# Two of eight key projections moved ahead of the cross attention's scores, around the first layer norm's transposes

## The chip, the cores and the metric

The kernel runs on one core of one Trainium2 chip. The metric is the device time of one execution in microseconds (us); the time before is the median of three runs. Four engines compute here: TensorE (PE, whose weight loads are listed apart as PEld), VectorE (DVE), ScalarE (ACT) and GpSimd (POOL). SyncE (SP) and POOL issue the transfers.

## What is computed

Three small attention layers run first; then six decoder layers work on 8 batches of 112 tokens of width 256, with a context of 375 rows of width 128 for each batch. The decoder layers are nearly the whole time. Cut to what matters, one of them is:

```python
def step(t, p):
    tn = _ln(t, norm_g, norm_b)
    t = _mha(tn, tn, skv, sq, sow, sob, tgt_mask) + t      # self attention, 16 heads of 64
    tn = _ln(t, norm_g, norm_b)
    t = _mha(src, tn, ckv, cq, cow, cob, src_mask) + t     # cross attention over the 375 context rows
    tn = _ln(t, pg, pb)
    return t + (jax.nn.relu(tn @ w1 + b1) @ w2 + b2), None

def _mha(s, t, kv_w, q_w, o_w, o_b, mask):
    k, v = jnp.split(s @ kv_w, 2, axis=-1); q = t @ q_w    # then 16 heads
    scores = jnp.where(mask == 0, -1e9, q @ k.T * D ** -0.5)
    return softmax(scores) @ v @ o_w + o_b
```

## The kernel before, in words

The 8 batches are taken as 4 pairs. The main loop (`for l`, `for p`) runs 6 layers x 4 pairs = 24 iterations, all alike, each on the 224 tokens of a pair. Each engine has a program of its own, written out by hand; they meet only in semaphores. PSUM is used as eight banks with names (proj0, proj1, score0, score1, tr0, tr1, sum0, sum1). `fill` (line 621) makes PE wait until the bank's last content has been taken out (`taken`), and `filled` makes the engine that takes it out wait until PE is ready (`ready`). ACT takes out proj0, DVE takes out proj1, and each does so in its program's order.

The iteration is skewed: while the cross attention of one pair runs, PE also makes the next pair's self attention queries, keys and values. In order, PE's part of an iteration is

- the first quarter of the next values (line 898; `values` at line 801 makes one 112x512 chunk out of six matmuls), the self attention's output `out_rows` (line 902, into sum1 and proj1), then chunks 2 and 1 of the values (line 903, into proj0 and proj1);
- the transposes of the layer norm that follows (`normed`, line 906, into sum0; they wait until DVE has written the normed tokens, line 1284), and chunk 3 of the values (line 907, into proj1);
- eight query projections of the cross attention with c_q (into sum0 and sum1, line 913), between them the products with c_kT (line 924), which ACT and DVE take out in two parts (qc_high, qc_low);
- the cross scores: 28 steps t (line 932), each three matmuls into score0 or score1 (line 947). Score t waits until DVE has taken the maxima of score t - 2 (line 944). After the scores of certain steps PE makes one of the eight key chunks of the next pair (`KEY_STEPS`, line 948; two products over 128 rows, four matmul instructions, into proj0 for even chunks and proj1 for odd ones), in later steps one of eight query chunks (`QUERY_STEPS`), and from step 11 on the products of probabilities and context (`SUM_STEPS`, line 966);
- the rest of the cross attention, the feed-forward part, and the next pair's self attention.

In step t of the scores DVE takes the maxima (line 1559), a reciprocal of step t - 1 (line 1568), the transposes of the probabilities of step t - 3 (line 1577), and, where an odd key chunk was made, copies it out (`keys`, line 1431). ACT makes the exponentials (line 1043) and copies out the even key chunks (line 1137); POOL multiplies by the reciprocals (line 602).

The weights of the keys, w_k, are loaded once per layer by SP (line 372), behind the last query chunk of a layer's third pair. The counters `QC`, `Q_END` and `MAIN` tell the engines how many fills of a bank lie ahead.

Of the kernel before, what the change touches and what calls it, by code (L numbers as in the profile page):

```python
# [38 lines left out]
def attention_layers(nc, x, ctx_nat, ctx_tr, self_mask, ctx_mask, front, dec, out):  # L39
# [23 lines left out]
    V2 = HDIM // 512  # L63
# [15 lines left out]
    SELF_MASKED = -1.0e30  # L79
    HALF = HC // 2  # L80
    SA_OUT = 0
    QC = {"proj0": V2, "proj1": 1 + V2, "tr0": 0, "tr1": 0}
    QC_SETS = (("proj0", "proj1"), ("tr0", "tr1"))
    QC_FILLS = HALF // 2
    Q_END = 1 + V2 + QC_FILLS + HC
# [19 lines left out]


    DUOS = SG // 2
    KEY_STEPS = {t: c for c, t in enumerate((1, 2, 3, 4, 6, 7, 9, 10))}
    QUERY_STEPS = {t: c for c, t in enumerate((14, 16, 17, 19, 21, 23, NT, NT + 2))}
    SUM_STEPS = {HT * m + t: (m, i) for m in range(HALVES - 1) for i, t in enumerate((11, 13, 15))}  # L110
    SUM_STEPS.update({NT + 4 + i: (HALVES - 1, i) for i in range(PIECES)})
# [55 lines left out]
    with scope:  # L167
# [453 lines left out]
        def _(pe):  # L621
# [262 lines left out]
            for l in range(L):  # L884
                for p in range(PAIRS):
# [4 lines left out]
                    def weights(name):  # L890
                        pe.wait_ge(loaded[name], (l + 1) * 16)
# [10 lines left out]
                    out_rows(at, [oT[:, c, :] for c in range(HC)], [w_o[:, c, :] for c in range(HC)], slots=OUT_SLOTS)  # L902
                    values(at, (2, 1))


                    normed(at, 0, "sum0")
                    values(at, (3,))
                    weights("c_q")
                    emptied(at, "sum0")
                    weights("c_kT")  # L910
# [21 lines left out]
                    for t in range(END):  # L932
                        if t < NT:
                            b, tile = t // TB, slice(t % TB * P, (t % TB + 1) * P)
                            if b == 0:

                                before, last = (t * P - 1) // S // G, ((t + 1) * P - 1) // S // G
                                if t == 0 or last > before:
                                    for name in QC_SETS[last % 2]:
                                        pe.wait_ge(taken[name], at.emptied(name, fills[name] - QC_FILLS + last // 2 + 1))  # L940
                            if t < 2:
                                pe.wait_ge(negmax_ready, at.base("negmax"))
                            else:
                                pe.wait_ge(negmax_ready, at.at("negmax", t - 1))

                            high, low = (a[:, b, tile] for a in (qc_high, qc_low))
                            project(at, f"score{t % 2}", [high, high, low], [ctx_parts[:, n, b, :] for n in (0, 1, 0)])
                        if t in KEY_STEPS:
                            c = KEY_STEPS[t]
                            if c == 0:  # L950
                                pe.wait_ge(loaded["w_k"], (next_layer + 1) * 16)
                            projected(at, f"proj{c % 2}", w_k, tnT_next_full, c)
                        if t in QUERY_STEPS:
                            c = QUERY_STEPS[t]
                            if c == 0:
                                pe.wait_ge(loaded["w_q"], (it + 1) * 16)
                            projected_in_parts(at, f"proj{c % 2}", w_vq_parts, tnT_next_high, tnT_next_low, c)
                        if t in SUM_STEPS:
                            m, piece = SUM_STEPS[t]
                            if piece == 0:  # L960
                                pe.wait_ge(turned, at.at("turned", HT * (m + 1)))
                                sum_banks = [fill(at, name) for name in SUM_BANKS]
                            for j in range(piece * (KB // PIECES), (piece + 1) * (KB // PIECES)):
                                for g, (name, bank) in enumerate(zip(SUM_BANKS, sum_banks)):
                                    keys_of = slice(g * R, g * R + KEYS[j])
                                    ins = pe.matmul(bank[:, 0:HT * R], ctx4[keys_of, m // (HALVES // NB), j, :],  # L966
                                                    pT[keys_of, m % 2, :, j * R:(j + 1) * R],
                                                    start=j == 0, stop=j == KB - 1)
                                    if j == KB - 1:
                                        done(ins, name)  # L970
                        if t == SCORE_0:
                            for i in range(2):
                                pe.wait_ge(taken[f"proj{i}"], at.emptied(f"proj{i}", at.n[f"proj{i}"] - 1 + i))
                            self_scores(at, 0)
# [52 lines left out]
        def _(act):  # L1027
# [148 lines left out]
            for l in range(L):  # L1176
                for p in range(PAIRS):
                    at = Place(MAIN_LOOP, l * PAIRS + p)

                    values(at, 0)  # L1180
                    values(at, 1)
                    normed(at, tnT, norm, "sum0")
                    def upper_part(c):

                        name = QC_SETS[c // 2 % 2][c % 2]
                        act.wait_ge(ready[name], at.at(name, QC[name] + c // 4 + 1))
                        first = c // 2 * G + c % 2
                        copy(heads(qc_high, first), banks[name][:, 0:2 * T2].rearrange("p (n b s) -> p n b s", n=2, b=NB))\
                            .then_inc(high_ready, 1)

                    for n in range(0, HC + 2, 2):
                        if n < HC:
                            bank = filled(at, "sum0")
                            copy(qcaT[:, n, :], bank[:, 0:T2]).then_inc(taken["sum0"], 1)
                        if n >= 2:
                            upper_part(n - 2)
                            upper_part(n - 1)
                    at.n["proj0"] += QC_FILLS
                    at.n["tr0"] = QC_FILLS
                    def contexts(m):  # L1200
                        for g, name in ((0, "sum0"), (2, "tr0")):
                            bank = filled(at, name)
                            copy(context_rows(m, g), bank[:, 0:HT * R].rearrange("p (t q) -> p t q", q=R)).then_inc(taken[name], 1)

                    for t in range(NT):
                        row = prob[:, t % PROBS, 0:S2]
                        softmax_row(at, t, row, row, -1.0, G * SG + t)
                        if KEY_STEPS.get(t, 1) % 2 == 0:
                            keys(at, KEY_STEPS[t])
                        if QUERY_STEPS.get(t, 1) % 2 == 0:  # L1210
                            queries(at, QUERY_STEPS[t])
                        if t in TAKE_STEPS:
                            contexts(TAKE_STEPS[t])
                    queries(at, HC - 2)
                    contexts(2)
                    self_exponentials(at, 0)
                    contexts(3)
                    chunk(at, oT[:, 0:2, :].rearrange("p c t -> p (c t)"), 2 * T2)
                    self_exponentials(at, 1)
                    chunk(at, oT[:, 4:6, :].rearrange("p c t -> p (c t)"), 2 * T2)  # L1220
                    self_exponentials(at, 2)
                    self_exponentials(at, 3)
                    self_probabilities(at, 0)
                    attended(at, 0)
                    act.wait_ge(loaded["small"], (l + 1) * (16 * SMALL))
                    normed(at, tnT, pre, "proj0")
                    self_probabilities(at, 2)
                    for c in range(0, FC, 2):
                        if c < FC // 2:
                            self_exponentials(at, 4, range(c, c + 2))  # L1230
                        chunk(at, hT[:, c, :], T2, ACT.Relu, bias=f_b1[:, c:c + 1])
                        if c < FC // 2:
                            self_exponentials(at, 5, range(c, c + 2))
                        else:
                            self_exponentials(at, 6, range(c - FC // 2, c - FC // 2 + 2))
                    self_exponentials(at, 7)
                    self_probabilities(at, 4)
                    normed(at, tnT_next_full, norm, "proj0", True)
                    self_probabilities(at, 6)
                    attended(at, 2)  # L1240
                    assert at.n["proj0"] == MAIN["proj0"] and at.n["tr0"] == MAIN["tr0"] and at.n["sum0"] == MAIN["sum0"]
# [3 lines left out]
        def _(dve):  # L1245
# [256 lines left out]
            for l in range(L):  # L1502
                for p in range(PAIRS):
# [23 lines left out]
                    normed(at, tw)  # L1527
                    values(at, 0)
                    values(at, 1)
                    new_smask(it + 1)  # L1530
                    def lower_part(c):

# [141 lines left out]
```

## Time and profile before

| | us |
|---|---|
| median of three runs | 2946.46 |
| lowest and highest of them | 2946.38, 2948.57 |
| the profiled execution | 2949.26 |
| its span, first to last instruction | 2947.4 |
| one iteration of the main loop, from 308.60 to 418.80 | 110.2 |

The profiled execution is 1.86 us longer than its span and 2.80 us above the median of the runs. Engines are idle and busy within one iteration at different places, so the shares of the whole say little on one stage; the iteration that is read here closely is the sixth, whose layer norm transposes start at 860.20 us. In the timelines, a row is a group of like instructions: its start, its length, the engine, the line, the operation, output and inputs, how many, and in brackets the time for which the engine had been idle and what ended that. A matmul's length runs to the end of its result, so the next one starts before it ends.

### The profile page before, as it was taken

Reading aid. Unit: us, or ns where it says so; the run is one execution under the profiler, and the core shown is the slowest. Engines: PE = TensorE matmul, PEld = TensorE weight load, DVE = VectorE, ACT = ScalarE, POOL = GpSimd, SP = SyncE. Lnnn points to the kernel's source line nnn. Section 1 sums busy time; section 2 is a strip of 40 time slices with the busy share of each in tenths; the row PEclk is TensorE's granted clock in tenths of the full one; section 3 lists DMA queues with packets and bytes.
Section 4 is the critical chain, followed back from the end, with each engine's and each line's share of the span. In section 5 each row is a group of like instructions: output and inputs, shape, how many; then the busy total and the mean of one; then the engine's idle time right before and its main releaser. Section 6 shows DMA issues by size and latency. Waiting matters only on the chain.

```text
span 2947.4 us, 63938 instructions
## 1 busy us (share of the span) xinstructions
PE 2802.5 (95%) x24232; PEld 2340.4 (79%) x24232; DVE 1705.6 (58%) x6436; ACT 1304.4 (44%) x4273; POOL 1082.8 (37%) x1265
## 2 busy tenths in 40 slices
PE   6767999999999999999999999999999999999999
PEld 4545888888888888888888888888888888888887
DVE  2344656656656656656656655655655655655655
ACT  2223445445444444444444444444444444444444
POOL 2552333433433433433433333333333333333333
PEclk9978999999999999999999999999999999999999
DMA  6645022133222133222133222133222133222120
GB/s 202 241 185 189 32 83 58 35 112 98 67 81 58 40 107 99 74 73 57 49 98 99 82 65 58 56 91 99 88 59 58 62 85 101 88 57 57 59 57 14
DMA packets 148055, 248.56 MB, mean 84 GB/s; under 512 B 16733, under 2 KB 122790, under 8 KB 141478
## 3 DMA queue, kind: packets, MB, share of 16 engines
q1 hardware_dynamic: 140838, 143.79, 18.0%
q0 software_dynamic: 6912, 100.67, 9.4%
q8 instruction: 195, 3.19, 0.5%
q14 instruction: 110, 0.90, 0.1%
HBM read 218.35 MB, written 26.08 MB: 83 GB/s over the span
## 4 chain that ended last, share of the span: by engine, by line
PE 84%; DVE 5%; DMA 3%; POOL 2%; issue 2%; SPq 2%; ACT 1%; DVEq 0%; POOLq 0%; ACTq 0%
PE proj L645 18%; PE sum L966 16%; PE score L645 13%; PE proj L665 9%; PE sum L665 9%; PE sum L645 6%; PE proj L987 3%; PE score L819 2%; PE sum L843 2%; PE proj L924 2%; PE tr L830 1%; PE tr L924 1%; POOL rstd L522 1%; PE tr L966 1%; PE proj L637 1%
## 5 line engine op out<-in xcount | busy, mean ns | idle before, releaser
L602 POOL TENSOR_TENSOR prob<-prob,rtotal 128x375 f32<-128x375 f32 x672 | 543.4, 811 | 685.7 <-DVE rtotal L1568 684.7
L1043 ACT ACTIVATE prob<-prob,negmax 128x375 f32<-128x375 f32 (+1 forms) x686 | 417.7, 609 | 444.0 <-DVE negmax L1559 414.1
L966 PE MATMUL sum<-pT,ctx 32*128 32x224 f32 (+1 forms) x4608 | 500.6, 358 | 15.1 <-DVE qcT L1551 15.1
L966 PE MATMUL tr<-pT,ctx 32*128 32x224 f32 (+1 forms) x4608 | 500.7, 358 | 0.0
L966 PEld LDWEIGHTS sum<-pT,ctx 32*128 32x128 f32 (+1 forms) x4608 | 417.9, 185 | 68.3 <-issue 62.8
L1559 DVE CUSTOM_DVE_ANT_0 prob<-score,cbias 128x375 f32<-128x375 f32 x672 | 357.1, 531 | 186.3 <-PE score L645 180.4
L966 PEld LDWEIGHTS tr<-pT,ctx 32*128 32x128 f32 (+1 forms) x4608 | 417.0, 185 | 0.0
L645 PE MATMUL score<-ctx_parts,qc_high 128*128 128x376 f32 x1344 | 390.9, 372 | 0.0
L1577 DVE STREAM_TRANSPOSE pT<-prob 128x384 f32<-128x384 f32 x672 | 372.6, 558 | 0.0
L564 POOL TENSOR_TENSOR prob<-prob,rtotal 112x448 f32<-112x448 f32 x200 | 186.4, 932 | 452.3 <-DVE rtotal L1426 452.3
L1122 ACT ACTIVATE prob<-prob,negmax 112x112 f32<-112x112 f32 x800 | 298.8, 377 | 85.5 <-DVE negmax L1444 85.5
L645 PEld LDWEIGHTS score<-ctx_parts,qc_high 128*128 128x128 f32 x1344 | 222.0, 189 | 59.3 <-issue 57.2
L645 PE MATMUL score<-ctx_parts,qc_low 128*128 128x376 f32 x672 | 224.8, 335 | 0.0
L1444 DVE CUSTOM_DVE_ANT_0 prob<-score,sbias 112x112 f32<-112x112 f32 x800 | 167.3, 270 | 35.4 <-PE score L819 34.9
L645 PE MATMUL proj<-pT,w_k 128*128 128x224 f32 x768 | 176.4, 352 | 0.0
L645 PE MATMUL proj<-tnT,f 128*128 128x224 f32 x768 | 165.1, 363 | 11.0 <-ACT tnT L1104 11.0
L1129 ACT ACTIVATE v<-proj 112x512 f32<-112x512 f32 x50 | 29.9, 598 | 322.2 <-PE proj L645 322.2
L645 PE MATMUL sum<-tnT,c_q 128*128 128x224 f32 x768 | 162.0, 359 | 0.0
L645 PEld LDWEIGHTS proj<-tnT,f 128*128 128x128 f32 x768 | 135.6, 189 | 26.7 <-issue 15.5
L645 PEld LDWEIGHTS sum<-tnT,c_q 128*128 128x128 f32 x768 | 138.6, 189 | 18.4 <-issue 13.3
L1122 ACT ACTIVATION_READ_ACCUMULATOR prob<-prob,negmax 112x1 f32 x800 | 151.4, 189 | 0.0
L645 PEld LDWEIGHTS proj<-pT,w_k 128*128 128x128 f32 x768 | 140.1, 189 | 1.1
(241 smaller groups left out, 5090.4 us busy)
## 6 DMA issues: line engine op xcount, KB each, us to landing
w_vq_parts<-sa_v_parts POOLq DMA_DIRECT2D x24, 2048.0 KB, 9.1
w_vq_parts<-sa_q_parts POOLq DMA_DIRECT2D x24, 2048.0 KB, 8.5
ctx<-ctx SPq DMA_DIRECT2D x192, 176.0 KB
sa_q_parts<-w_vq_parts SPq DMA_DIRECT2D x12, 1024.0 KB, 5.7
sa_v_parts<-w_vq_parts SPq DMA_DIRECT2D x12, 1024.0 KB, 5.2
f<-ff_w SPq DMA_DIRECT2D x12, 1024.0 KB, 8.4
cmask<-ctx_mask SPq DMA_DIRECT2D x24, 375.0 KB, 4.3
w_k<-sa_kv SPq DMA_DIRECT2D x6, 1024.0 KB, 5.5
```

What stands on the lines that cost most here:

```text
L564: pool.tensor_tensor(pr, pr, rtotal[0:S, G * g:G * g + G].unsqueeze(2).broadcast_to([S, G, S]), ALU.mult)\
L602: pool.tensor_tensor(row, row, rtotal[:, G * SG + i:G * SG + i + 1].broadcast_to([P, S2]), ALU.mult).then_inc(prob_ready, 1)
L645: ins = pe.matmul(bank[0:w.shape[1], 0:m.shape[1]], w, m, start=k == 0, stop=k == len(weights) - 1)
L665: ins = pe.matmul(bank[0:S, col:col + E], a, w, start=k == 0, stop=k == len(terms) - 1)
L924: ins = pe.matmul(bank[:, i * T2:(i + 1) * T2], c_kT[rows, c + i, :], qcaT[rows, c + i, :], start=True, stop=True)
L966: ins = pe.matmul(bank[:, 0:HT * R], ctx4[keys_of, m // (HALVES // NB), j, :], pT[keys_of, m % 2, :, j * R:(j + 1) * R], start=j == 0, sto ...
L987: ins = pe.matmul(bank[n * D:(n + 1) * D, c % 2 * T2:(c % 2 + 1) * T2], c_v[:, h * D:(h + 1) * D], cT[:, :, h * S:(h + 1) * S], start=True ...
L1043: act.activation(o, i, ACT.Exp, bias=negmax[0:rows, col:col + 1], scale=scale, accum_out=total[0:rows, col:col + 1]).then_inc(exp_ready, 1)
L1122: ins = act.activation(row, row, ACT.Exp, bias=negmax[0:S, col:col + 1], scale=-1.0, accum_out=total[0:S, col:col + 1])
L1444: ins = dve.tensor_tensor_reduce(out=prob[0:S, k % PROBS, h * S:(h + 1) * S], in0=banks[name][0:S, h * S:(h + 1) * S], in1=sbias[:, g // G ...
L1559: dve.tensor_tensor_reduce(out=prob[:, t % PROBS, 0:S2], in0=banks[name][:, 0:S2], in1=cbias[:, t // TB, :], scale=-SCALE, scalar=3.4e38, ...
L1577: dve.transpose(pT[:, m % 2, i % HT, :], prob[:, i % PROBS, 0:S2B]).then_inc(turned, 1)
```

## The change

`EARLY_KEYS = 2`: key chunks 0 and 1 leave the score steps. PE makes chunk 0 (into proj0) behind value chunks 2 and 1, ahead of the transposes, and chunk 1 (into proj1) right behind value chunk 3, ahead of the c_q projections. The wait for w_k moves with chunk 0. The six chunks that stay are made in steps 1, 2, 4, 6, 8, 10 and not in eight steps 1, 2, 3, 4, 6, 7, 9, 10. ACT copies chunk 0 out behind its value chunks, ahead of its work on the transposes; DVE copies chunk 1 out behind its value chunks, ahead of the new mask. `QC` counts one more fill of proj0 and proj1.

```diff
-    QC = {"proj0": V2, "proj1": 1 + V2, "tr0": 0, "tr1": 0}
+    EARLY_KEYS = 2
+    QC = {"proj0": V2 + EARLY_KEYS // 2, "proj1": 1 + V2 + EARLY_KEYS // 2, "tr0": 0, "tr1": 0}
...
-    KEY_STEPS = {t: c for c, t in enumerate((1, 2, 3, 4, 6, 7, 9, 10))}
+    KEY_STEPS = {t: c for c, t in enumerate((1, 2, 4, 6, 8, 10), EARLY_KEYS)}
...
                     values(at, (2, 1))
 
+                    pe.wait_ge(loaded["w_k"], (next_layer + 1) * 16)
+                    c = 0
+                    projected(at, f"proj{c % 2}", w_k, tnT_next_full, c)
 
                     normed(at, 0, "sum0")
                     values(at, (3,))
+                    c = 1
+                    projected(at, f"proj{c % 2}", w_k, tnT_next_full, c)
                     weights("c_q")
...
                             c = KEY_STEPS[t]
-                            if c == 0:
-                                pe.wait_ge(loaded["w_k"], (next_layer + 1) * 16)
                             projected(at, f"proj{c % 2}", w_k, tnT_next_full, c)
...
                     values(at, 0)
                     values(at, 1)
+                    keys(at, 0)
                     normed(at, tnT, norm, "sum0")
...
                     values(at, 0)
                     values(at, 1)
+                    keys(at, 1)
                     new_smask(it + 1)
```

The last two hunks are ACT's program (line 1180) and DVE's (line 1528).

## Rows read from the trace of the kernel before

**Rows 1.** Page, chain that ended last: share of the span by engine.

```profile
PE 84%; DVE 5%; DMA 3%; POOL 2%; issue 2%; SPq 2%; ACT 1%; DVEq 0%; POOLq 0%; ACTq 0%
```

**Rows 2.** Stretches: length, busy PE, PEld, DVE, ACT, POOL (instructions), PE clock, DMA.

```profile
308.60:418.80 110.20, 108.20 (x968) 91.21 (x968) 66.34 (x257) 51.17 (x168) 40.59 (x49) 1.00 0.20 58
872.46:885.00 12.54, 12.54 (x70) 12.02 (x68) 12.31 (x47) 9.25 (x28) 7.22 (x9) 1.00 0.00 1
```

**Rows 3.** What PE waited for: us in total, times, longest.

```profile
PE sum L966 <- DVE qcT L1551: 15.1, 25, 0.6
...
PE sum L637 <- DVE qcT L1284: 10.6, 24, 0.8
```

**Rows 4.** Chain in order of time: a key chunk, then a score.

```profile
879.36 0.76 PE proj L645 x4
880.11 0.52 PE score L645 x3
```

**Rows 5.** Timeline of PE around the layer norm's transposes, sixth iteration.

```profile
859.14 0.63 PE L645 MATMUL proj<-w_vq_parts,tnT_next_low 128*112 128x512 f32 x2
860.20 0.60 PE L637 MATMUL sum<-ident,qcT 112*128 112x112 f32 x4 [0.44 <-DVE qcT L1284]
860.80 1.19 PE L645 MATMUL proj<-w_vq_parts,tnT_next_high 128*112 128x512 f32 x4
861.83 0.62 PE L645 MATMUL proj<-w_vq_parts,tnT_next_low 128*112 128x512 f32 x2
862.29 3.19 PE L645 MATMUL sum<-tnT,c_q 128*128 128x224 f32 x16
```

**Rows 6.** Timelines of DVE, then of ACT, same stretch.

```profile
860.06 0.68 DVE L1411 COPY v<-proj 112x512 f32<-112x512 f32 x1
862.49 0.69 DVE L1411 COPY v<-proj 112x512 f32<-112x512 f32 x1 [1.75 <-PE proj L645]
...
864.00 0.39 DVE L1542 COPY oT<-sum 128x224 f32<-128x224 f32 x1 [0.55 <-PE sum L645]
...
858.42 0.60 ACT L1129 ACTIVATE v<-proj 112x512 f32<-112x512 f32 x1 [7.70 <-PE proj L645]
860.84 0.97 ACT L1104 ACTIVATE tnT<-sum,norm 128x224 f32<-128x224 f32 x2 [1.83 <-PE sum L637]
```

**Rows 7.** Timeline of PE's weight loads, same stretch.

```profile
860.80 0.75 PEld L645 LDWEIGHTS proj<-w_vq_parts,tnT_next_high 128*112 128x112 f32 x4 [0.21 <-DVE v L1411]
```

**Rows 8.** Timeline of DVE in score steps 4, 7 and 8.

```profile
877.76 0.55 DVE L1559 CUSTOM_DVE_ANT_0 prob<-score,cbias 128x375 f32<-128x375 f32 x1 [0.16 <-PE score L645]
...
881.09 0.51 DVE L1559 CUSTOM_DVE_ANT_0 prob<-score,cbias 128x375 f32<-128x375 f32 x1
...
882.09 0.35 DVE L1411 COPY kT<-proj 128x224 f32<-128x224 f32 x1
882.36 0.53 DVE L1559 CUSTOM_DVE_ANT_0 prob<-score,cbias 128x375 f32<-128x375 f32 x1
```

**Rows 9.** Timeline of SP: load of the second layer's w_k.

```profile
586.83 0.39 SPq L372 DMA_DIRECT2D w_k<-sa_kv  x1
```

**Rows 10.** Timeline of PE from score 9 to the first probability products.

```profile
881.74 0.55 PE L645 MATMUL score<-ctx_parts,qc_high 128*128 128x376 f32 x2
...
883.06 0.58 PE L645 MATMUL score<-ctx_parts,qc_high 128*128 128x376 f32 x2
...
884.24 0.66 PE L645 MATMUL score<-ctx_parts,qc_high 128*128 128x376 f32 x2
...
885.00 0.46 PE L966 MATMUL sum<-pT,ctx 32*128 32x224 f32 x2
```

**Rows 11.** Timeline of DVE in score step 23 of the sixth iteration.

```profile
906.39 0.55 DVE L1559 CUSTOM_DVE_ANT_0 prob<-score,cbias 128x375 f32<-128x375 f32 x1 [1.33 <-PE score L645]
```

**Rows 12.** Stretches ahead of the main loop, columns as in rows 2.

```profile
245.00:251.00 6.00, 0.05 (x1) 0.08 (x2) 4.73 (x12) 0.00 (x0) 0.90 (x2) 0.71 0.27 76
251.00:256.00 5.00, 3.79 (x12) 3.22 (x13) 0.04 (x1) 1.32 (x3) 0.00 (x0) 0.50 1.04 388
```

## The prediction, made before the changed kernel ran

> **What bounds the kernel now.** I read the chain that ended last first: 84% of it is PE's [rows 1]. Then the main loop by stretches: of an iteration's 110.20 us PE is busy for 108.20, at a clock of 1.00 [rows 2]. So nearly each us that PE loses or gains ends up in the time, 24 times. What is left to win is in PE's waits, and two of them return in every iteration: 10.6 us in total ahead of the layer norm's transposes, where chunk 0 is to go, and 15.1 us ahead of probability products [rows 3]. The share of the whole hides one thing, which the stretch from score 0 to the first probability products shows: in its 12.54 us PE is busy all the time, but DVE too, for 12.31 us [rows 2]. Two engines share that bound. Work taken from PE alone shortens it only until DVE is the last.
>
> **Part 1, chunk 0 ahead of the transposes: no cost.** What is the price of a chunk? Its four matmuls take 0.76 us in the chain [rows 4]. Value matmuls follow each other every 0.23 us (two from 861.83 to 862.29), so PE is free behind value chunk 1 at 859.14 + 2 x 0.23 = 859.60, and the transposes start at 860.20 [rows 5]. The bank is free: ACT has emptied proj0 at 858.42 + 0.60 = 859.02 [rows 6]. Chunk 0 thus runs from 859.60 to 860.36, and the transposes come 0.16 later than now. That is covered. Behind the transposes PE waits 0.21 for DVE to copy value chunk 1 out of proj1 [rows 7]; without that wait it would go on at 860.59, so the transposes take 0.39. From 860.36 they end at 860.75, and value chunk 3 starts at 860.80 as now, because DVE's copy ends at 860.06 + 0.68 = 860.74 [rows 6] whatever PE does. If the cover were gone, up to 0.16 would count. ACT takes chunk 0 out before the transposes' result: a copy of 128x224 inside a gap of 1.83, in which it waits now [rows 6]. Its work on the transposes shifts by about 0.16 from 860.84, takes 0.97, and is needed only by c_q, which part 2 moves back to 864.11.
>
> **Part 2, chunk 1 behind value chunk 3: a new wait.** Both use proj1, one right behind the other. Chunk 1 can't start until DVE has copied value chunk 3 out, and that copy can't start until its last matmul is done: it runs from 862.49 to 863.18 [rows 6]. PE started 0.06 behind such a copy (860.74 to 860.80) [rows 5, 6], so chunk 1 starts at 863.24. A restart costs a little: the four value matmuls from 860.80 to 861.83 take 1.03, not 4 x 0.23 = 0.92 [rows 5], 0.11 more. Then 0.76 for the chunk: c_q starts at 863.24 + 0.11 + 0.76 = 864.11, where it starts now at 862.29 [rows 5]. **That is 1.82 us later**: 0.95 of wait, 0.11 of restart, 0.76 of work. Queued on DVE behind its new wait for chunk 1 are the mask and the copy that stands at 864.00, which moves along with c_q and waited 0.55 for PE [rows 6]; the chunk's copy of 0.35 [rows 8] fits there, as DVE can start it shortly behind 864.11 and c_q's second result comes at 864.00 + 1.82. On PE everything to the end of the iteration is queued behind the wait. On SP and POOL nothing moves: value chunk 3 is still the third fill of proj1, for which POOL's load of the query weights waits, and the last query chunk keeps its number. The wait for w_k comes earlier in the iteration, but that load is issued at 586.83 [rows 9], and the fourth iteration starts at 308.60 + 3 x 110.2 = 639.2, so a landing of 50 us would still be in time: nothing.
>
> In the timeline the weight load of value chunk 3 starts at 860.80 with its matmul, behind the same wait [rows 7]. The Trainium skill (TensorE: Matmul & The Clock Gate, Step-by-step: what each phase is for) says that weight loads are pulled ahead of matmuls still in flight. By that rule the restart's 0.11 would be saved, 2.6 us of the whole; the row speaks against it for a load that stands behind a wait.
>
> **Part 3, the score steps with six chunks.** Two chunks fewer are 2 x 0.76 = 1.52 us of PE's work. How much of it comes back is set by DVE. A step costs DVE 1.00 (881.09 to 882.09), and 0.27 more where a chunk is copied (882.09 to 882.36) [rows 8]. Steps 0 to 3 hardly change: chunks still follow scores 1 and 2, and DVE gets there late. At step 4 DVE now waits 0.16 for PE [rows 8]; without chunk 2 behind score 3 it doesn't, and starts at 877.76 - 0.16 = 877.60, or 0.08 earlier where it overlaps: 877.55. From there it never waits: steps 5 and 6 at 878.56 and 879.57 (1.01 each), a copy, step 7 at 880.85, step 8 at 881.86, now 882.36 [rows 8]. Score 10 waits for the maxima of step 8, as score 9 now waits for those of step 7: 881.74 behind 881.09, 0.65 [rows 8, 10]. So score 10 stands at 882.51, the chunk behind it and score 11 follow as they do now behind score 9 (881.74 to 883.06, 1.32), at 883.83, and the products 0.76 later (884.24 to 885.00), at 884.59, now 885.00 [rows 10]. Steps rounded the other way give 0.46. **So 0.41 to 0.46 comes back; I take 0.45.** The bound from rows 2 agrees: DVE's 0.23 of idle and the 0.27 of the one copy that it loses make 0.50 at most. The least is the copy alone, 0.27. From step 12 on PE sets the pace (DVE waits 1.33 for it in step 23 [rows 11]), and the earlier end is passed on.
>
> **Sum.** 1.82 - 0.45 = 1.37 us a pair, 24 times: 32.9 us. The profiled execution of 2949.26, its span of 2947.4 and 1.86 around it, would become 2982.2. It lies 2.8 above the median of the runs, so I predict 2946.46 + 32.9 = 2979.4 for the median. Bounds: part 2 from 1.71 (no restart) to 1.82, part 1 from 0 to 0.16, part 3 from 0.27 to 0.50. Together 1.21 to 1.71 a pair, 2975.5 to 2987.5.
>
> **Rivals.**
>
> The score steps give back all of it (same, within 0.2%, the other side of my forecast). If DVE's step could shrink, because its 1.00 is partly waiting, PE alone would set the stretch: of 12 x 0.52 + 8 x 0.76 = 12.32 [rows 4] there remain 12 x 0.52 + 6 x 0.76 = 10.80, and 12.54 - 10.80 = 1.74 comes back. 1.82 - 1.74 leaves 0.08, or 2946.46 + 1.9 = 2948.4. It decides at a DVE step of 10.80 / 12 = 0.90. For it: PE is shown busy through all of the stretch [rows 2]. Against it: DVE is busy for 98% of it, and the rows between 881.09 and 882.36 follow without idle time [rows 8].
>
> Later waits swallow part of the delay. Ahead of the third lot of probability products PE waits 0.6 for DVE's copies [rows 3]. If these didn't move, 1.37 - 0.60 = 0.77 a pair would remain, 2964.9. Against it: the step ahead of those copies had itself waited 1.33 for PE's score [rows 11], so they move along.
>
> The clock falls. The granted clock has been 1.00 through the iteration read here, with waits of up to 0.8 in it [rows 2, 3]; it stood at 0.50, the lower level of 1.2 GHz, behind a stretch of 6.00 us in which PE had worked for 0.05 [rows 12]. The new gap of 0.95 is near the first and far from the second. If the clock did fall through the sixteen c_q matmuls behind chunk 1, which take 3.19 [rows 5], they would take twice that: 24 x 3.19 = 77 us more, some 3056. The Trainium skill (TensorE: Matmul & The Clock Gate, A second HAM failure mode: psum-queue depth-cycling) tells of kernels whose short idle times between groups of matmuls, while cycling through PSUM banks, made the clock oscillate. No row here shows that.
>
> That chunk 1 needn't wait, so that the change is faster, would need a second bank: chunk 1 in another than proj1. The code has none.
>
> **How the numbers follow.** Forecast 0.88; steps that give all back 0.05; later waits 0.04; the clock 0.02; something that makes it faster 0.01. The range must leave out no more than 2 in 10: it holds the forecast's bounds and, at its lower end, the later waits, 2964 to 2988. A measurement of this kernel can tell about 0.2%, 5.9 us, from no change. Only the first rival lies within that: faster 0.02, same 0.05, slower 0.93.
>
> **What would show it right or wrong.** Right: PE's waits list gains a row of 24 times about 0.8 (from the end of a value matmul's result at about 862.45 to 863.24) for DVE's copy in line 1411, and loses that of 10.6 for line 1284; value chunk 3 starts as long after the layer norm as before; the stretch from score 0 to the first products is 12.1 long, with DVE idle in next to none of it and gaps in PE's scores. Wrong in part 1: the transposes push value chunk 3. Wrong in part 3: the stretch is 11.0 or shorter, or stays at 12.5. Wrong in the sum: all three hold and the iteration isn't 1.37 longer; then the difference lies behind step 11.

## The result, and the profile after

The changed kernel takes 2977.19 us (median of 6 runs, 2974.90 to 2979.10), the kernel before 2948.80 in the 6 runs beside it: 1.0100 times as long, 95% interval 1.0088 to 1.0111. It is slower by 28.4 us. The profiled execution has a span of 2977.2 us, 29.8 more than before.

What PE waited for in the changed kernel (us in total, times, longest). Lines behind the edits have moved: 1411 is now 1416, 1284 is 1289, 966 is 970, 645 is 646.

```profile
PE proj L646 <- DVE v L1416: 18.8, 24, 0.8
PE sum L970 <- DVE qcT L1557: 15.4, 25, 0.7
...
PE score L646 <- DVE negmax L1565: 7.5, 24, 0.3
```

The row of 10.6 us for the transposes [rows 3] is gone. Two rows of 24 have come: 18.8 for DVE's copy of the values, and 7.5 in the scores for DVE's maxima.

The timeline of PE around the layer norm, sixth iteration (answers to [rows 5]):

```profile
865.38 0.62 PE L646 MATMUL proj<-w_vq_parts,tnT_next_low 128*112 128x512 f32 x2
865.84 0.92 PE L646 MATMUL proj<-pT,w_k 128*128 128x224 f32 x4
866.59 0.55 PE L638 MATMUL sum<-ident,qcT 112*128 112x112 f32 x4
867.04 1.18 PE L646 MATMUL proj<-w_vq_parts,tnT_next_high 128*112 128x512 f32 x4
868.06 0.63 PE L646 MATMUL proj<-w_vq_parts,tnT_next_low 128*112 128x512 f32 x2
869.47 1.02 PE L646 MATMUL proj<-pT,w_k 128*128 128x224 f32 x4 [0.79 <-DVE v L1416]
870.33 3.19 PE L646 MATMUL sum<-tnT,c_q 128*128 128x224 f32 x16
```

DVE's copies, and PE's weight load for chunk 1, in the same stretch (answers to [rows 6, 7]):

```profile
866.30 0.68 DVE L1416 COPY v<-proj 112x512 f32<-112x512 f32 x1
868.72 0.69 DVE L1416 COPY v<-proj 112x512 f32<-112x512 f32 x1 [1.74 <-PE proj L646]
870.53 0.39 DVE L1416 COPY kT<-proj 128x224 f32<-128x224 f32 x1 [1.12 <-PE proj L646]
```

```profile
869.47 0.68 PEld L646 LDWEIGHTS proj<-pT,w_k 128*128 128x128 f32 x4 [1.23 <-DVE v L1416]
```

From value chunk 1's last two matmuls to value chunk 3 it is 867.04 - 865.38 = 1.66, as before (860.80 - 859.14): chunk 0 has cost nothing. From value chunk 3 to c_q it is 3.29, before 1.49: chunk 1 has cost 1.80.

The stretch from score 0 to the first probability products, its window line (length, busy PE, PEld, DVE, ACT, POOL, clock, transfers), then the scores at its end:

```profile
880.50:892.47 11.97, 11.66 (x62) 10.41 (x61) 11.90 (x46) 9.00 (x27) 7.22 (x9) 1.00 0.00 1
```

```profile
890.53 0.58 PE L646 MATMUL score<-ctx_parts,qc_high 128*128 128x376 f32 x2 [0.31 <-DVE negmax L1565]
...
891.12 0.92 PE L646 MATMUL proj<-pT,w_k 128*128 128x224 f32 x4
891.71 0.66 PE L646 MATMUL score<-ctx_parts,qc_high 128*128 128x376 f32 x2
...
892.47 0.46 PE L970 MATMUL sum<-pT,ctx 32*128 32x224 f32 x2
```

It is 11.97 long and was 12.54 [rows 2]: 0.57 of PE's 1.52 us less work has come back. DVE is busy for 11.90 of it, PE no longer for all of it. Together 1.80 - 0.57 = 1.23 us an iteration, 24 x 1.23 = 29.5, close to the 29.8 by which the spans differ. In the chain that ended last PE has fallen from 84% [rows 1] and DVE has risen:

```profile
PE 78%; DVE 11%; issue 3%; DMA 3%; ACT 2%; POOL 2%; SPq 2%; DVEq 0%; ACTq 0%; POOLq 0%
```

### The profile page after: what moved, and what is told of

It is laid out like the page before. It is cut to its first block, busy times and chain, and to the rows that moved or that the text cites. A ratio compares the mean times of both kernels' runs of the same rounds, so it can differ in the third digit from the quotient of the medians.

```text
span 2977.2 us, 63938 instructions
## 1 busy us (share of the span) xinstructions
PE 2817.7 (95%) x24232; PEld 2338.4 (79%) x24232; DVE 1707.0 (57%) x6436; ACT 1306.5 (44%) x4273; POOL 1082.2 (36%) x1265
## 4 chain that ended last, share of the span: by engine, by line
PE 78%; DVE 11%; issue 3%; DMA 3%; ACT 2%; POOL 2%; SPq 2%; DVEq 0%; ACTq 0%; POOLq 0%
PE proj L646 17%; PE sum L970 15%; PE proj L666 9%; PE sum L666 8%; PE score L646 8%; PE sum L646 5%; DVE prob L1565 3%; PE proj L991 3%; PE score L820 2%; PE sum L844 2%; DVE pT L1583 2%; PE proj L930 2%; PE tr L831 1%; DVE qc_low L1542 1%; PE tr L970 1%
## 5 line engine op out<-in xcount | busy, mean ns | idle before, releaser
L970 PE MATMUL sum<-pT,ctx 32*128 32x224 f32 (+1 forms) x4608 | 500.6, 358 | 15.4 <-DVE qcT L1557 15.4
L646 PE MATMUL proj<-pT,w_k 128*128 128x224 f32 x768 | 178.9, 355 | 18.8 <-DVE v L1416 18.8
L646 PE MATMUL proj<-tnT,f 128*128 128x224 f32 x768 | 165.2, 363 | 10.9 <-ACT tnT L1108 10.9
L646 PEld LDWEIGHTS proj<-pT,w_k 128*128 128x128 f32 x768 | 140.6, 189 | 32.0 <-DVE v L1416 29.5
```

The source lines that it names most:

```text
L646: ins = pe.matmul(bank[0:w.shape[1], 0:m.shape[1]], w, m, start=k == 0, stop=k == len(weights) - 1)
```

## The experiments

Three lengths of the sixth iteration tell these kernels apart: from value chunk 1's last two matmuls to value chunk 3 (1.66 or 1.67 in all twelve, so it is left out of the table), from value chunk 3 to c_q, and from score 0 to the first probability products. From c_q to score 0 it is 10.17 or 10.18 in all of them, and the eleventh iteration has the same lengths within 0.03. The fifth column is 24 times the sum of the two changes; the sixth is what the medians differ by, and the last the ratio to the kernel before, run beside it.

| kernel | value chunk 3 to c_q | score 0 to products | change of both | 24 times | measured | ratio and interval |
|---|---|---|---|---|---|---|
| before | 1.49 | 12.54 | | | | |
| the change | 3.29 | 11.97 | +1.23 | +29.5 | +28.4 | 1.0100 (1.0088 to 1.0111) |
| chunk 0 alone | 1.48 | 12.35 | -0.20 | -4.8 | -4.0 | 0.9986 (0.9978 to 0.9995) |
| chunk 1 alone | 3.35 | 12.54 | +1.86 | +44.6 | +45.7 | 1.0159 (1.0145 to 1.0173) |
| chunk 1 alone, banks alternate | 3.36 | 12.17 | +1.50 | +36.0 | +36.4 | 1.0123 (1.0109 to 1.0137) |
| chunk 1 in the other bank | 2.24 | 11.97 | +0.18 | +4.3 | +5.8 | 1.0023 (1.0014 to 1.0032) |
| both chunks left out | 1.47 | 11.97 | -0.59 | -14.2 | -13.6 | 0.9953 (0.9941 to 0.9966) |
| the change, ACT copies | 3.30 | 11.68 | +0.95 | +22.8 | +21.0 | 1.0070 (1.0058 to 1.0082) |
| the change, early steps | 3.29 | 12.21 | +1.47 | +35.3 | +34.6 | 1.0117 (1.0102 to 1.0132) |
| before, ACT copies | 1.48 | 12.43 | -0.12 | -2.9 | -2.1 | 0.9991 (0.9982 to 1.0000) |
| chunk 0 alone, banks exchanged | 1.48 | 12.24 | -0.31 | -7.4 | -6.0 | 0.9976 (0.9966 to 0.9985) |
| chunk 0 alone, ACT copies | 1.48 | 12.04 | -0.51 | -12.2 | -10.0 | 0.9964 (0.9951 to 0.9976) |

The two lengths account for each time within about 2 us, so nothing of size hides elsewhere in the iteration. Added up over all 24 iterations of the profiled execution, and not read off one, their changes come within 0.7 us of the fifth column.

**Theory 1** is that of the prediction: chunk 0 is free under DVE's copy of value chunk 1; chunk 1 pays its work and a wait for DVE's copy of value chunk 3; the score stretch is held by DVE as well as by PE and gives back little. **Theory 2**: a chunk moved out of the score steps costs about half of the loss, wherever it goes. **Theory 3**: the wait at proj1 is only where a delay shows that would fall elsewhere.

### Chunk 0 alone

```diff
-    KEY_STEPS = {t: c for c, t in enumerate((1, 2, 4, 6, 8, 10), EARLY_KEYS)}
+    KEY_STEPS = {t: c for c, t in enumerate((2, 3, 4, 6, 7, 9, 10), 1)}
...
                     values(at, (3,))
-                    c = 1
-                    projected(at, f"proj{c % 2}", w_k, tnT_next_full, c)
```

(against the changed kernel; DVE's early copy goes too, and `QC` counts one more in proj0 only)

> Chunk 0 alone goes ahead of the transposes; chunk 1 stays in step 2, so seven chunks remain in the score steps and DVE copies out four of them as before. Theory 1 (chunk 0 is free because value chunk 3 waits for DVE's copy anyway; the score stretch is held by DVE): from the end of value chunk 1 to value chunk 3 nothing changes, the stretch from score 0 to the first products falls from 12.54 to about 12.35 (DVE loses its idle time, no copy), -0.18 x 24 = -4.3 us against before, about 2944.5. Theory 2 (each moved chunk costs about half of the loss, whatever its place): +0.6 x 24 = +14 us against before, about 2963.

Measured: 2942.46 against 2946.49, 4.0 faster. Its timeline of PE shows the chunk and no wait around it:

```profile
857.04 0.63 PE L646 MATMUL proj<-w_vq_parts,tnT_next_low 128*112 128x512 f32 x2
857.50 0.92 PE L646 MATMUL proj<-pT,w_k 128*128 128x224 f32 x4
858.26 0.55 PE L638 MATMUL sum<-ident,qcT 112*128 112x112 f32 x4
858.70 1.18 PE L646 MATMUL proj<-w_vq_parts,tnT_next_high 128*112 128x512 f32 x4
```

858.70 - 857.04 = 1.66 again, with 0.76 of chunk in it, and the stretch falls to 12.35 as expected. Half of the change, made alone, is a small gain. Theory 2 falls.

The stretch shows one thing more. Step 1 has no chunk now, so PE is early at score 2 and waits 0.30 there for DVE's maxima of score 0, in each of the 24 iterations, while DVE is busy for 12.25 of the 12.35:

```profile
870.35:882.70 12.35, 12.05 (x66) 11.25 (x65) 12.25 (x47) 9.00 (x27) 7.22 (x9) 1.00 0.00 1
```

```profile
871.94 0.60 PE L646 MATMUL score<-ctx_parts,qc_high 128*128 128x376 f32 x2 [0.30 <-DVE negmax L1562]
```

### Chunk 1 alone, twice

```diff
-    KEY_STEPS = {t: c for c, t in enumerate((1, 2, 4, 6, 8, 10), EARLY_KEYS)}
+    KEY_STEPS = {1: 0, 3: 2, 4: 3, 6: 4, 7: 5, 9: 6, 10: 7}
...
-                    pe.wait_ge(loaded["w_k"], (next_layer + 1) * 16)
-                    c = 0
-                    projected(at, f"proj{c % 2}", w_k, tnT_next_full, c)
```

(against the changed kernel; the wait for w_k then stands ahead of chunk 1, ACT's early copy goes, and `QC` counts one more in proj1 only)

> Chunk 1 alone goes behind value chunk 3; chunk 0 stays in step 1. Theory 1 (all of the loss is chunk 1's place behind value chunk 3 in the same bank): c_q starts 1.80 later than before, the transposes wait 0.44 as before, the stretch from score 0 falls to about 11.95 (DVE loses one copy and its idle time): +1.21 x 24 = +29 us against before, the whole loss of the change, about 2977. Theory 2 (each moved chunk costs half): +14 us, about 2963.

Measured: 2992.20, 45.7 slower than before, far over what either theory had said. c_q comes 1.86 later, nearly as expected; but the stretch stays at 12.54. The reason is in its weight loads, in score step 3:

```profile
884.42 0.68 PEld L646 LDWEIGHTS proj<-pT,w_k 128*128 128x128 f32 x4 [0.44 <-ACT kT L1130]
```

With chunk 1 gone from step 2, chunks 0 and 2 follow each other in proj0, and chunk 2 waits 0.44 until ACT has copied chunk 0 out, between its exponentials. That wait was built into the experiment, not into the change. So it was made again with an order in which the banks alternate:

```diff
-    KEY_STEPS = {1: 0, 3: 2, 4: 3, 6: 4, 7: 5, 9: 6, 10: 7}
+    KEY_STEPS = {1: 0, 2: 3, 4: 2, 6: 5, 7: 4, 9: 7, 10: 6}
```

> Chunk 1 alone behind value chunk 3 again, with the other seven in an order in which the banks alternate (chunks 0, 3, 2, 5, 4, 7, 6 in steps 1, 2, 4, 6, 7, 9, 10). In the run before, chunks 0 and 2 followed each other in proj0 and chunk 2 waited 0.44 for ACT. Theory 1: that wait is gone, DVE again loses one copy, and the stretch falls from 12.54 to about 12.2; c_q starts 1.86 later as in that run: (1.86 - 0.32) x 24 = +37 us against before, about 2984. If the steps had nothing to do with it, the stretch stays at 12.54 and the time at +45, about 2992.

Measured: 2983.09, 36.4 slower, with a stretch of 12.17:

```profile
876.86 0.61 PE L646 MATMUL score<-ctx_parts,qc_high 128*128 128x376 f32 x2
...
889.03 0.46 PE L967 MATMUL sum<-pT,ctx 32*128 32x224 f32 x2
```

Chunk 1's place alone costs all of the loss and more. By the table this iteration is 0.27 longer than that of the change: 0.20 in the score steps, which chunk 0 still burdens here, and 0.07 ahead of c_q, a difference that stays open (see the end).

### Chunk 1 in the other bank

```diff
-                    projected(at, f"proj{c % 2}", w_k, tnT_next_full, c)
+                    projected(at, "proj0", w_k, tnT_next_full, c)
...
                     normed(at, tnT, norm, "sum0")
+                    keys(at, 1)
```

(chunk 1 behind value chunk 3; ACT's program copies it out behind its work on the transposes, DVE's no longer does; the counters of proj0 and proj1 follow)

> As the changed kernel, but chunk 1 goes into proj0 and ACT copies it out, so that it needn't wait for DVE's copy of value chunk 3. Theory 1 (the wait for the bank is the cost): the wait of 0.79 before chunk 1 is gone, c_q starts 0.75 later than before and not 1.80, the score stretch stays at 11.97: (0.75 - 0.57) x 24 = +4 us against before, about 2953, 24 less than the changed kernel. Theory 3 (the wait only shows a delay that would fall elsewhere, at c_q or at c_kT's products, where PE then waits for ACT's or DVE's copies): less than 5 us of it come back, about 2973.

Measured: 2952.27, 5.8 slower than before, where the change is 28.4 slower. PE's timeline behind the same value matmuls:

```profile
862.45 0.62 PE L646 MATMUL proj<-w_vq_parts,tnT_next_low 128*112 128x512 f32 x2
862.91 0.92 PE L646 MATMUL proj<-pT,w_k 128*128 128x224 f32 x4
863.66 2.62 PE L646 MATMUL sum<-tnT,c_q 128*128 128x224 f32 x13
```

The chunk starts 0.46 behind the last two value matmuls, and c_q 0.75 later. In the changed kernel those two lengths are 1.41 and 0.86. The 1.05 a pair between them is the bank's price: 0.95 of wait and 0.10 or 0.11 of restart, 25 us of the whole by these lengths, 22.6 by the medians. (The six runs of the kernel before beside the change have a median of 2948.80; the 14 to 21 beside the experiments have 2946.49 to 2947.29. The 28.4 may thus be some 2 us too low.) It doesn't return elsewhere, so theory 3 falls. What remains of chunk 1, its own 0.75, is still more than the score steps give back for both.

### Both chunks left out

```diff
-    KEY_STEPS = {t: c for c, t in enumerate((1, 2, 3, 4, 6, 7, 9, 10))}
+    KEY_STEPS = {t: c for c, t in enumerate((1, 2, 4, 6, 8, 10), 2)}
```

(against the kernel before; the wait for w_k stands ahead of chunk 2, and the counters follow)

> The kernel before with chunks 0 and 1 left out of the loop altogether (the keys of heads 0 to 3 aren't renewed), the other six in steps 1, 2, 4, 6, 8, 10: what the score steps give back by themselves. Theory 1 (DVE holds the stretch): 11.97 in place of 12.54, -0.57 x 24 = -13.7 us against before, about 2935. Rival (PE's work sets the stretch): 12.54 - 1.52 = 11.0, -36 us, about 2912.

Measured: 2932.87, 13.6 faster, with a stretch of 11.97, to 0.01 the changed kernel's:

```profile
869.92 0.61 PE L645 MATMUL score<-ctx_parts,qc_high 128*128 128x376 f32 x2
...
881.89 0.46 PE L966 MATMUL sum<-pT,ctx 32*128 32x224 f32 x2
```

1.52 us of PE's work less in each iteration, done nowhere else, and with it one copy of DVE's and one of ACT's, is worth 0.57. That is the direct measure of what the score steps give back, and the rival by which they give back all of it (36 us) falls.

### Who holds the score stretch

Two kernels change only who copies the chunks out, DVE or ACT; PE's program stays as it is. First in the changed kernel:

```diff
                         if KEY_STEPS.get(t, 0) % 2 == 1:
-                            keys(at, KEY_STEPS[t])
+                            at.next("proj1")
```

(DVE's program; ACT gets a copy out of proj1 at the same step)

> The changed kernel, but ACT and not DVE copies out the three odd chunks of the score steps (still through proj1). PE's work and order are the same. Theory 1 (DVE holds the score stretch): DVE loses three copies of 0.27, two of them ahead of the point that counts; worked through the steps the stretch falls from 11.97 to about 11.6, -0.36 x 24 = -8.6 us against the changed kernel, about 2966 with before at 2946.5. Rival (the return stopped at 0.57 because of PE's own sequence): no change against the changed kernel, about 2975.

Measured: 2968.30, 21.0 slower than before, some 7.4 less than the change's 28.4; the stretch falls from 11.97 to 11.68, where about 11.6 was expected. Theory 1 holds: PE's sequence alone didn't stop the return. Its window line, with DVE now busy for 11.32 and not 11.90:

```profile
874.62:886.30 11.68, 11.64 (x62) 10.50 (x61) 11.32 (x44) 9.49 (x29) 7.22 (x9) 1.00 0.00 1
```

Then the same in the kernel before:

> The kernel before, with all eight chunks in their steps, but all copied out by ACT: DVE is relieved and PE is not. Theory 1 (two engines share the bound): PE needs 12 x 0.52 + 8 x 0.76 = 12.32 and a little waiting, so the stretch falls from 12.54 to 12.4 at best, -2 to -3 us, about 2944; chunk 0 early alone gave 0.19 of the stretch, and both together 0.50. Rival (DVE alone holds it): four copies of 0.27 fewer, -0.5 or more, -12 us, about 2934.

Measured: 2944.56, 2.1 faster, at the edge of what can be told from nothing. Its window line:

```profile
868.10:880.53 12.43, 12.43 (x70) 12.10 (x68) 11.75 (x44) 10.13 (x31) 7.32 (x10) 1.00 0.00 1
```

By its busy time DVE now has 0.68 to spare, and that brings 0.11: with all eight chunks PE is the last there. Relieving PE by chunk 0 brings 0.19 of the stretch (in steps that make it wait 0.30 at score 2), relieving DVE brings 0.11. The next kernel relieves both, and has its chunks in other steps.

### A version that beats both

Chunk 0 alone early, the seven others in steps 1, 2, 3, 4, 6, 7, 9, all copied out by ACT:

```diff
-    KEY_STEPS = {t: c for c, t in enumerate((2, 3, 4, 6, 7, 9, 10), 1)}
+    KEY_STEPS = {t: c for c, t in enumerate((1, 2, 3, 4, 6, 7, 9), 1)}
...
                         if KEY_STEPS.get(t, 1) % 2 == 0:
                             keys(at, KEY_STEPS[t])
+                        if KEY_STEPS.get(t, 0) % 2 == 1:
+                            c = KEY_STEPS[t]
+                            act.wait_ge(ready["proj1"], at.at("proj1", QC["proj1"] + QC_FILLS + c // 2 + 1))
+                            copy(kT[:, c, :], banks["proj1"][:, 0:T2]).then_inc(taken["proj1"], 1)
```

(against chunk 0 alone; DVE's copies go as above)

> Chunk 0 alone early, the seven others in steps 1, 2, 3, 4, 6, 7, 9, all seven copied out by ACT. Theory 1: nothing is lost around the layer norm, and with no copies on DVE the stretch falls from 12.54 to about 12.0: -0.55 x 24 = -13 us against before, about 2933; PE's work of 12 x 0.52 + 7 x 0.76 = 11.56 is the floor. Rival (ACT, which gets about 1.05 per step with a copy, becomes the last engine and DVE's reciprocals wait for its exponentials): the stretch stays at 12.3 to 12.5, 2941 to 2946.

Measured: 2937.33, 10.0 faster than before (ratio 0.9964, 0.9951 to 0.9976).

```profile
870.72:882.76 12.04, 12.04 (x67) 11.29 (x65) 11.27 (x41) 9.69 (x30) 7.06 (x9) 1.00 0.00 1
```

0.50 of the stretch comes back, more than the 0.19 and 0.11 that each side brings by itself. That isn't shown to be the two reliefs alone: the chunks also stand in other steps than in chunk 0 alone. Step 1 has one again, and PE's 24 waits of 0.30 at score 2 are gone. No run has these steps with DVE copying, so how much of the 0.50 is the order stays open. ACT is busy for 9.69 of 12.04 and isn't the last.

A milder form exchanges the banks, so that DVE copies three of the seven chunks and not four (in steps 1, 2, 3, 4, 6, 8, 10):

```diff
-                            projected(at, f"proj{c % 2}", w_k, tnT_next_full, c)
+                            projected(at, f"proj{(c + 1) % 2}", w_k, tnT_next_full, c)
```

(which chunks ACT and DVE copy out is exchanged with it, and the counters follow)

> Chunk 0 alone early; the seven others in steps 1, 2, 3, 4, 6, 8, 10 with the banks exchanged, so that ACT copies out chunks 1, 3, 5, 7 and DVE 2, 4, 6: DVE loses one copy and nothing is added around the layer norm. Theory 1: stretch about 12.2, -0.37 x 24 = -9 us against before, about 2937.5, better than chunk 0 alone with DVE's four copies (-4). Rival (DVE's copies don't matter): as that one, about 2942.5.

Measured: 2941.34, 6.0 faster, with a stretch of 12.24. The stretch lies where it was expected; the time alone doesn't tell the two theories apart, since the rival's 2942.5 is near, and the stretch doesn't show the copy's share by itself, since here too the steps differ from those of chunk 0 alone.

### The change with its chunks in early steps

```diff
-    KEY_STEPS = {t: c for c, t in enumerate((1, 2, 4, 6, 8, 10), EARLY_KEYS)}
+    KEY_STEPS = {t: c for c, t in enumerate((1, 2, 3, 4, 6, 7), EARLY_KEYS)}
```

> The changed kernel with its six chunks in steps 1, 2, 3, 4, 6, 7 and not in 1, 2, 4, 6, 8, 10. PE's work is the same. Theory 1 (DVE's steps decide, and score 11 waits for the maxima of step 9): all three of DVE's copies now come ahead of step 9 and it waits for PE at step 4 again; the stretch becomes about 12.3 in place of 11.97, +0.36 x 24 = +9 us against the changed kernel, about 2984. Rival (PE's amount of work decides): no change, about 2975.

Measured: 2981.89, 34.6 slower than before, some 6 more than the change. The same work, in other steps, makes the stretch 12.21 and not 11.97:

```profile
889.72 0.58 PE L646 MATMUL score<-ctx_parts,qc_high 128*128 128x376 f32 x2 [0.60 <-DVE negmax L1565]
...
890.63 0.60 PE L646 MATMUL score<-ctx_parts,qc_high 128*128 128x376 f32 x2 [0.16 <-DVE negmax L1565]
```

Both last scores of the stretch now wait for DVE, which had its three copies ahead of step 9. So the steps that the change chose, 1, 2, 4, 6, 8, 10, aren't what costs; of the two orders they are the better one. 12.3 was expected: the products come 0.70 behind score 11 here, not the 0.76 that I took from the kernel before.

## Why the prediction was right

**Part 1** (no cost) held to the hundredth: 1.66 before and after, with the transposes 0.15 later, 1.21 in place of 1.06 behind the value matmuls, and swallowed by the wait for DVE's copy, as written. Chunk 0 alone shows it without chunk 1.

**Part 2** (1.82) measured 1.80. Its three terms stand in the timeline: PE is free at 868.06 + 0.46 = 868.52, DVE's copy ends at 868.72 + 0.69 = 869.41, the chunk starts 0.06 behind it at 869.47, a wait of 0.95; and from there to c_q it is 0.86, 0.11 more than the 0.75 of chunk 0 (866.59 - 865.84). The other bank removes the wait and the restart and leaves the work.

**Part 3** (0.45) was the term that was mis-sized: 0.57 came back. The failing step is that score 11 follows score 10 by 1.32 "as they do now behind score 9". Those 1.32 [rows 10] held a wait for DVE: score 10 stood at 883.06, 0.70 behind DVE's step 8 at 882.36 [rows 8], near the 0.65 at which I had let a score be released. Without it the distance is 891.71 - 890.53 = 1.18, and the 0.14 are the error. The right one stood in the same rows, between scores 10 and 11 themselves: 884.24 - 883.06 = 1.18. DVE's steps themselves came as worked out: behind score 0, step 8 was put at 881.86 - 872.46 = 9.40, and its row below stands at 889.86 - 880.50 = 9.36. Of these 0.04, 0.03 are a slip: 877.60 less 0.08 is 877.52, not 877.55. The bound of 0.50 from the busy times was wrong too: an instruction of DVE that needn't wait starts 0.08 before the shown end of the one ahead of it (890.86 and 890.94 below), so a wait of DVE's costs 0.08 more than the idle time that is shown. The one of 0.16 ahead of step 4 [rows 8] was worth 0.24, and with it alone and the copy's 0.27 the bound is passed.

DVE's steps 8 and 9 in the changed kernel, with the transposes of step 8, which end at 890.94 by their length:

```profile
889.86 0.51 DVE L1565 CUSTOM_DVE_ANT_0 prob<-score,cbias 128x375 f32<-128x375 f32 x1
...
890.38 0.56 DVE L1583 STREAM_TRANSPOSE pT<-prob 128x384 f32<-128x384 f32 x1
890.86 0.51 DVE L1565 CUSTOM_DVE_ANT_0 prob<-score,cbias 128x375 f32<-128x375 f32 x1
```

**Sum.** 1.37 a pair was forecast, 1.23 measured; 24 x 0.14 = 3.4 us too much, 2.9 of them from part 3. The forecast was also made on a median of before of 2946.46, and the six runs beside the change gave 2948.80. The two errors point opposite ways, so 2979.4 lies nearer to 2977.19 than its terms deserve.

**The rivals.** That the steps give all back fell with the two chunks left out. Later waits swallowed nothing: the wait ahead of the third lot of products is 15.4 us in total, before 15.1 [rows 3]. Two waits of PE's return in every iteration that the prediction didn't count, ahead of a projection for ACT and ahead of other transposes for DVE, 11.0 and 7.2 us in total; they stay as well, at 10.9 and 7.2. The clock stayed up with the new wait in it, as this window of the changed kernel shows (1.00 is the clock, the higher of the two levels, 2.4 GHz):

```profile
866.00:870.40 4.40, 3.62 (x19) 2.78 (x19) 1.68 (x4) 1.32 (x3) 1.91 (x2) 1.00 0.13 26
```

The Trainium skill (TensorE: Matmul & The Clock Gate, A second HAM failure mode: psum-queue depth-cycling) warns of an oscillating clock where PE idles between groups that cycle through banks; this kernel, with a gap of 0.95 in each iteration, doesn't show it: the granted clock is 1.00 from 308.60 us to 2970, 7 us before the end.

## What to carry to other kernels

Before filling a gap in an engine's program, look at which bank the filler writes and who has to empty it: the same chunk cost only its own 0.75 us in a bank that had long been emptied, and 1.05 us a pair more in one that the product ahead had just filled. Where two engines are both busy through a stretch, taking work from one gives back little, and one should ask for what the other can give up at the same time: 0.19 and 0.11 alone, 0.50 together with another order of steps. A distance between two instructions that is read from a trace may hold a wait for the very thing that one is changing; compare it with the same pair where nothing waits.

## What was not expected

An experiment that moves one part can build a wait that neither kernel has: 0.44 in chunk 1 alone, because two chunks in a row used one bank.

A wait on PE cost more than its idle time here: the first matmuls behind it took 0.11 longer together. The weight load of chunk 1 starts at 869.47, with its matmul and not during the wait. The Trainium skill (TensorE: Matmul & The Clock Gate, Step-by-step: what each phase is for) has weight loads pulled ahead of matmuls in flight; behind a wait that another engine has to end, no run here shows that. These runs can't settle it either: `fill` puts the wait ahead of the whole product, so in the program it stands ahead of the weight load too.

With the wait for w_k directly ahead of chunk 1, in the two kernels that move chunk 1 alone, c_q comes another 0.06 or 0.07 later (3.35 and 3.36 in place of 3.29). That a second wait has to be passed there would explain it, but it wasn't tried by itself and stays open.
